# Eight-core cross and causal attention with two expert stages: zeros taken from a standing tile, three pauses in the weight fetches, and another order of the cross attention's step

## Chip, cores and metric

One Trainium2 chip, eight cores, each with two of the sixteen sequences and a copy of all weights. The metric is the device time in microseconds of the slowest core for one execution.

## What is computed

```python
x = x + L0_xattn(_layernorm(x), ctx, ctx, gamma)        # 8 heads over channels, softmax
x = x + L0_ffn(_layernorm(x), ...)                      # 16 experts, top 4, clipped gated units
x = x + L1_xattn(_layernorm(x), ctx, ...)               # see below
x = x + L1_ffn(_layernorm(x), ...)                      # causal attention, then 8 experts, top 2
# L1_xattn: layer norm; q, qx, k, v from inputs rounded to fp8 (weights with scales);
#   kx, vx from the context (w_kv_x); norms per head of q, k, qx, kx; 8 groups of 2 + 2 heads:
p = softmax(q @ k.T / sqrt(128)); o = p @ v             # own tokens, 128 keys
px = softmax(qx @ kx.T / sqrt(128)); ox = px @ vx       # context, 128 keys
out = fp8(concat(o, ox) / (smooth...)) @ wproj
```

## The kernel before, in words

Each core runs five stages in order: the first attention, sixteen expert steps (tag b), the cross attention (c), the causal attention (d) and sixteen half-expert steps (e). Every stage writes one list of operations per engine with `ticks`: in step t an engine issues, in the order of the `stages` list, operation f for unit t - lag; where a `tail` is given, the last units are issued in that written order instead. Semaphore waits tie the engines together. All engines work through their lists strictly in order.

**Weights.** Each chunk (two bf16 halves, 1024 to 1536 columns) is fetched in three moves: `load` (POOL, line 194) copies the upper half; `negate` (ACT, line 208) writes its negative into the lower; `lower` (POOL, line 217) adds the original by an accumulating transfer. `fetch(n)` is `lower(n)` and `load(n + 4)`. There are 16 slots; `w.used` counts chunks that PE is done with. In stage b step u fetches chunk 7 + u on POOL and negates 8 + u on ACT (lines 552 to 555 and 600 to 603). Chunks 0 to 15 are b, 16 to 19 the context heads' (x), 20 to 35 c, 36 to 43 d, 44 to 59 e. In c, d and e the tables `LOADS`, `LOWERS`, `NEGATES` name the chunks of each step.

**Between b and c.** PE fills eight banks with keys and values of the context (`ContextHeads.fill`, line 863), ACT evacuates them (line 872). `double_norm` does the layer norm: DVE variance, POOL root (line 937), DVE norm, PE transposes. `CrossTokens` makes four scaled versions of the tokens on ACT (line 1062), rounds them to fp8 on DVE, and splits them in two bf16 halves, the upper on ACT (line 1074), the lower on DVE (line 1094). POOL issues one fetch ahead of the root and three behind it; ACT's negations stand between the splits. At the head of the attention POOL writes a tile of zeros (line 1236), with which PE clears the bank of the output sums (line 1273).

**A step of the cross attention** (unit u = one group of heads of one sequence, 16 units): PE projects queries (`project_q`), then keys and values (`project_kv`, both line 1315); ACT evacuates both (1411, 1418) and negates a chunk; DVE takes statistics (1481, 1491, 1499); POOL the roots (1249); DVE normalises (1507). One step later PE transposes them (`turn_qk`, 1328) and ACT evacuates them with scales (`evac_qk`, 1438, four instructions). Then come PE's scores (1339), DVE's minimum (1532), ACT's exponentials (1427), DVE's reciprocal (1539), POOL's scaling (1229), PE's transposes (`turn_prob`, 1348), ACT's evacuation (`evac_prob`, 1451), PE's `weighted` products (1359), DVE's smoothing and five rounding operations (1546, 991 to 995) and PE's `out_proj` (1374). Only one bank holds projected queries, one the projected keys and values; `project_q(u)` waits for `evac_q(u - 1)`. `weighted(u)` waits for `evac_prob(u)` (`probT_ok`) and for DVE's reading of the product before.

Of the kernel before, what the change touches and what calls it, by code (L numbers as in the profile page):

```python
# [17 lines left out]
P = 128  # L18
# [118 lines left out]
class Weights:  # L137
# [11 lines left out]

    LOADS = {  # L150
        "c": {**{u: [31 + u] for u in range(5)}, **{u: [27 + u] for u in range(9, 16)}},
# [4 lines left out]
        "c": {**{u: [27 + u] for u in range(9)}, 13: [36], 14: [37], 15: [38]},  # L156
# [4 lines left out]
        "c": {**{u: [28 + u] for u in range(8)}, 11: [36], 12: [37], 13: [38], 14: [39], 15: [40]},  # L161
# [49 lines left out]
    def lower(self, pool, n):  # L211

        r, (s, cols) = n % self.RING, self.cols(n)
        pool.wait_ge(self.negated, n + 1)
        if n >= self.RING:
            pool.wait_ge(self.lower_in[r], 16 * (n // self.RING))
        pool.dma_start(self.parts[1][:, s, cols], self.chunks[n], accum_op=ALU.add).then_inc(self.lower_in[r], 16)  # L217

# [259 lines left out]
def moe(k: Kernel, w: Weights, m: Moe, buf: MoeBuffers, scope, src, src_ok, out=None, beside=None):  # L478
# [58 lines left out]
    @block.gpsimd  # L537
    def _(pool):
        if rms:
            pool.memset(mv[:], 0.0).then_inc(consts, 1)  # L540
            w.planned(pool, tag, -1)
        else:
            w.fetch(pool, w.BEFORE - 1)
        for g in range(B):
            pool.wait_ge(var_ok, g + 1)
            pool.tensor_tensor(rstd[:, g:g + 1], var[:, g:g + 1], k.half[:, 0:1], ALU.pow).then_inc(rstd_ok, 1)
        pool.memset(logit[:], -BIG).then_inc(consts, 1)
        pool.memset(taken[:], -BIG).then_inc(consts, 1)
        if m.clipped:
            pool.memset(wT[:], 0.0).then_inc(zeroed, 1)  # L550

        def fetch(u):
            if m.clipped:
                w.fetch(pool, w.BEFORE + u)
            else:
                w.planned(pool, tag, u)
        ticks(STEPS, [(0, fetch)])

    @block.scalar
    def _(act):  # L560
# [39 lines left out]
        def negate(u):  # L600
            if m.clipped:
                w.negate(act, w.BEFORE + u + 1)
            else:
                w.negate_planned(act, tag, u)
# [233 lines left out]
class ContextHeads:  # L838
# [40 lines left out]
    def after_moe(self):  # L879

        w, FIRST = self.w, self.FIRST

        @self.k.block.tensor
        def _(pe):
            self.fill(pe, 3)
            self.fill(pe, 4)

        @self.k.block.scalar
        def _(act):
            for f in range(5):  # L890
                self.evacuate(act, f)

# [7 lines left out]
    def fetch(self, pool, i):  # L900
        self.w.fetch(pool, self.FIRST + i + self.w.BEFORE)

    def negate(self, act, i):
        self.w.negate(act, self.FIRST + i + self.w.BEFORE + 1)
# [6 lines left out]
def double_norm(k: Kernel, w: Weights, tag, first, second, scope, src_ok, heads=None):  # L911
# [18 lines left out]
    def _(pool):  # L930
        if heads:
            heads.fetch(pool, 0)
        else:
            w.planned(pool, tag, -1)
# [5 lines left out]
        if heads:  # L940
            for i in range(1, heads.CHUNKS):
                heads.fetch(pool, i)
# [92 lines left out]
class CrossTokens:  # L1035
# [5 lines left out]
    def __init__(self, k: Kernel, w: Weights, scope, buf, src_ok, heads):  # L1041
# [14 lines left out]
        def _(act):  # L1056
# [11 lines left out]
            for v in range(KINDS):  # L1068
                if v == N:
                    heads.negate(act, 0)  # L1070
                    heads.negate(act, 1)
# [4 lines left out]
            heads.negate(act, 2)  # L1076
# [79 lines left out]
def attention(k: Kernel, w: Weights, form, t, scope, target, heads=None):  # L1156
# [21 lines left out]
    zeros = sb("zeros", [P, B * D], BF16)  # L1178
# [10 lines left out]
    consts = k.sem(f"{tag}a_consts")  # L1189
# [25 lines left out]
    CONSTS = 1 if cross else 4  # L1215
# [19 lines left out]
    def _(pool):  # L1235
        pool.memset(zeros[:], 0.0).then_inc(consts, 1)
        if not cross:
            pool.tensor_copy(identb[:], ident[:]).then_inc(consts, 1)
            pool.memset(mask[:], 0.0).then_inc(consts, 1)
            pool.wait_ge(consts, 3)  # L1240
# [27 lines left out]
    def _(pe):  # L1268
        pe.wait_ge(consts, CONSTS)
        if cross:  # L1270
            pe.wait_ge(heads.out, heads.FILLS)

        zeroed = pe.matmul(F, zeros[:, 0:P], zeros[:], start=True, stop=True, skip_group_check=True)
# [107 lines left out]
        if cross:  # L1381
            stages = [(0, project_q), (0, project_kv), (1, turn_qk), (2, scores), (3, turn_prob), (4, weighted),
                      (6, out_proj)]
            tail = [(scores, 1), (turn_qk, 0), (out_proj, 5), (weighted, 3), (turn_prob, 2), (scores, 0),
                    (turn_prob, 1), (weighted, 2), (out_proj, 4), (out_proj, 3), (weighted, 1), (turn_prob, 0),
                    (out_proj, 2), (weighted, 0), (out_proj, 1), (out_proj, 0)]
# [9 lines left out]
    def _(act):  # L1396
# [64 lines left out]
        if cross:  # L1461
            stages = [(0, evac_q), (0, evac_kv), (0, negate), (1, evac_qk), (2, exps), (3, evac_prob)]
            tail = [(exps, 1), (evac_qk, 0), (evac_prob, 2), (evac_prob, 1), (exps, 0), (evac_prob, 0)]
# [7 lines left out]
    def _(dve):  # L1471
# [93 lines left out]
        if cross:  # L1565
            rounding_steps = [smoothed] + [rounds(i) for i in range(len(ROUND_FP8))]
            stages = [(1, normed), (3, reciprocal), (5, rounding_steps[0]), (0, statistics(0)), (5, rounding_steps[1]),
                      (0, statistics(1)), (5, rounding_steps[2]), (0, aggregate), (5, rounding_steps[3]),
                      (0, variance), (2, minimum), (5, rounding_steps[4]), (5, rounding_steps[5])]
            rounded = lambda n: [(f, n) for f in rounding_steps]  # L1570
            tail = [(normed, 0), (reciprocal, 2), (minimum, 1), *rounded(4), (reciprocal, 1), *rounded(3)[:4],
                    (minimum, 0), *rounded(3)[4:], *rounded(2)[:4], (reciprocal, 0), *rounded(2)[4:], *rounded(1),
                    *rounded(0)]
# [108 lines left out]
```

## Time and profile before

| | us |
|---|---|
| median of 3 runs | 410.15 (408.91 to 411.06) |
| the profiled execution's own time | 407.54 |
| its span, slowest core (core 1) | 405.8 |
| spans of the eight cores | 400.8 to 405.8 |
| busy PE, DVE, ACT, POOL in the span | 356.2, 283.5, 250.3, 170.3 |

Stages of core 1: first attention to about 50, experts b to 127, norm and tokens to 145, cross attention to 261, causal attention to 332, experts e to the end. A line of a timeline is one instruction, or some alike: its start from the beginning of the span, its length (of the group), engine, line, operation, what it writes and reads, and in brackets how long the engine idled before it and what ended that. An instruction's length includes its latency, so on one engine the next can start before it ends; times from one start to the next are the better measure of work.

### The profile page before, as it was taken

To read this page: it belongs to the slowest core of one execution; us is meant where nothing else is said; L and a number is where in the kernel's file an instruction comes from. 1 tells how busy PE (TensorE), PEld (TensorE's weight loads), DVE (VectorE), ACT (ScalarE), POOL (GpSimd) and SP (SyncE) were. 2 spreads that over 40 slices of the span, in tenths; PEclk is the share of its full clock that TensorE was granted. 3 is DMA by queue.
4 is the path that set the end of the run, shared out by engine and by line. 5 is a ranking of instruction groups with operands and counts; after the bars stand their busy time and mean duration, and the time that the engine had idled before them with its cause. 6 is when DMAs were issued, how large, how long until landed. Compare 5 with 4: busy or idle time off the path is not lost.

```text
span 405.8 us, 7886 instructions; the slowest of 8 cores (400.8 to 405.8 us)
## 1 busy us (share of the span) xinstructions
PE 356.2 (88%) x2696; PEld 279.7 (69%) x2696; DVE 283.5 (70%) x862; ACT 250.3 (62%) x586; POOL 170.3 (42%) x232
## 2 busy tenths in 40 slices
PE   7999989999899265889999988778699869999996
PEld 3665468887775155778889876445576737888885
DVE  3899578989895726789999999663365645444444
ACT  1765457654564946999879985055787735763331
POOL 4878724423242245555545653366425430410000
PEclk9999999999999868999999999899699998999999
DMA  5999999999999399983443572919999857898000
GB/s 95 144 139 141 150 154 154 152 154 156 154 162 159 48 137 155 139 112 45 60 66 59 81 96 43 118 16 132 151 157 150 120 87 113 119 152 120 2 0 28
DMA packets 20952, 44.81 MB, mean 110 GB/s; under 512 B 4384, under 2 KB 5424, under 8 KB 20912
## 3 DMA queue, kind: packets, MB, share of 16 engines
q0 software_dynamic: 17280, 43.00, 75.4%
q1 hardware_dynamic: 3488, 1.05, 1.3%
q8 instruction: 22, 0.36, 0.3%
q10 hardware_dynamic: 144, 0.26, 0.2%
q14 instruction: 18, 0.15, 0.1%
HBM read 87.03 MB, written 0.26 MB: 215 GB/s over the span
## 4 chain that ended last, share of the span: by engine, by line
PE 35%; DVE 20%; issue 16%; POOL 13%; DMA 11%; ACT 3%; DVEq 0%; POOLq 0%; ACTq 0%
PE ps L638 13%; DMA w_lower<-in_b_w 7%; PE ps L675 5%; POOL ca_rstd L1249 5%; DVE ca_nq L1507 4%; DVE ca_stats L1481 3%; PE ps L1374 3%; POOL w_lower L217 3%; DMA w_upper<-in_e_w 3%; PE ps L424 3%; PE ps L1315 2%; POOL w_upper L194 2%; PE ps L1339 2%; DVE ca_y L1546 2%; POOL a_prob L308 2%
## 5 line engine op out<-in xcount | busy, mean ns | idle before, releaser
L638 PE MATMUL ps<-m_XT,w_upper 128*128 128x256 bf16 x512 | 86.9, 275 | 0.5 <-DVE m_XT L729 0.5
L208 ACT ACTIVATE w_lower<-w_upper 128x1536 bf16<-128x1536 bf16 (+2 forms) x52 | 70.0, 1357 | 24.3 <-DMA w_upper<-in_x_w 9.3
L638 PE MATMUL ps<-m_XT,w_lower 128*128 128x256 bf16 x256 | 70.4, 275 | 0.0
L638 PEld LDWEIGHTS ps<-m_XT,w_upper 128*128 128x128 bf16 x512 | 50.4, 99 | 7.4 <-DVE m_XT L729 1.1
L675 PE MATMUL ps<-w_upper,m_hT 128*128 128x256 bf16 x256 | 43.6, 272 | 2.8 <-DVE x L824 2.6
L1315 PE MATMUL ps<-w_upper,ct_xs 128*128 128x256 bf16 (+1 forms) x256 | 35.6, 255 | 0.0
L675 PE MATMUL ps<-w_lower,m_hT 128*128 128x256 bf16 x128 | 34.9, 272 | 0.0
L803 DVE TENSOR_TENSOR m_hT<-m_hid,m_hT 128x512 bf16<-128x512 f32 x32 | 22.1, 690 | 16.6 <-ACT m_hT L599 16.5
L1438 ACT ACTIVATE ca_qk<-ps,cs_hw 128x256 f32<-128x256 f32 (+1 forms) x64 | 27.9, 539 | 5.4 <-PE ps L1328 5.4
L1229 POOL TENSOR_TENSOR ca_prob<-ca_prob,ca_rsum 128x512 f32<-128x512 f32 x16 | 16.8, 1050 | 33.3 <-DVE ca_rsum L1539 33.3
L1249 POOL TENSOR_TENSOR ca_rstd<-ca_var,half 128x6 f32<-128x6 f32 x16 | 22.0, 1376 | 18.8 <-DVE ca_var L1499 18.8
L217 POOL DMA_DIRECT2D w_lower<-in_e_w x16 | 14.2, 889 | 37.2 <-ACT w_lower L208 37.2
L675 PEld LDWEIGHTS ps<-w_upper,m_hT 128*128 128x128 bf16 x256 | 24.6, 98 | 7.6 <-DVE m_hT L803 2.7
L1315 PE MATMUL ps<-w_lower,ct_xs 128*128 128x256 bf16 (+1 forms) x128 | 29.5, 254 | 0.0
L638 PEld LDWEIGHTS ps<-m_XT,w_lower 128*128 128x128 bf16 x256 | 25.3, 99 | 3.2
L798 DVE TENSOR_TENSOR m_hid<-ps,m_sig 128x512 f32<-128x512 f32 x16 | 11.1, 692 | 23.1 <-ACT m_sig L591 23.1
L1427 ACT ACTIVATE ca_prob<-ps,ca_nmax 128x128 f32<-128x128 f32 x64 | 22.8, 379 | 7.1 <-DVE ca_nmax L1532 6.6
L1315 PEld LDWEIGHTS ps<-w_upper,ct_xs 128*128 128x128 bf16 x256 | 24.1, 102 | 2.8 <-issue 0.2
L217 POOL DMA_DIRECT2D w_lower<-in_b_w x16 | 14.2, 890 | 27.7 <-ACT w_lower L208 26.6
L599 ACT ACTIVATE m_hT<-m_hid 128x512 bf16<-128x512 f32 x32 | 19.9, 621 | 9.4 <-DVE m_hid L798 7.0
L591 ACT ACTIVATE m_sig<-ps 128x512 f32<-128x512 f32 x16 | 9.6, 597 | 24.3 <-PE ps L638 24.1
L1257 POOL TENSOR_TENSOR da_nq<-da_ra,da_rb 128x512 f32<-128x512 f32 (+1 forms) x16 | 14.5, 966 | 22.4 <-DVE da_rb L1523 22.4
(234 smaller groups left out, 958.2 us busy)
## 6 DMA issues: line engine op xcount, KB each, us to landing
w_upper<-in_b_w POOLq DMA_DIRECT2D x16, 384.0 KB, 10.7
w_lower<-in_b_w POOLq DMA_DIRECT2D x16, 384.0 KB, 11.9
w_upper<-in_e_w POOLq DMA_DIRECT2D x16, 384.0 KB, 10.6
w_lower<-in_e_w POOLq DMA_DIRECT2D x16, 384.0 KB, 10.2
w_upper<-in_c_w POOLq DMA_DIRECT2D x16, 320.0 KB, 12.8
w_lower<-in_c_w POOLq DMA_DIRECT2D x16, 320.0 KB, 10.0
w_upper<-in_d_w POOLq DMA_DIRECT2D x4, 384.0 KB, 7.5
w_lower<-in_d_w POOLq DMA_DIRECT2D x4, 384.0 KB, 7.2
```

The costliest lines, as they stand in the source:

```text
L208: act.activation(self.parts[1][:, s, cols], self.parts[0][:, s, cols], ACT.Copy, scale=-1.0).then_inc(self.negated, 1)
L217: pool.dma_start(self.parts[1][:, s, cols], self.chunks[n], accum_op=ALU.add).then_inc(self.lower_in[r], 16)
L599: act.activation(hT[:, s, 0].rearrange("p f t -> p (f t)"), hid[:, s, :], ACT.Copy).then_inc(h_hi, 1)
L638: mm = pe.matmul(GU[:, 2 * (u % 2) + half, blocks(f)], w.part(a, FIRST + u, at, at + P), XT[:, b, ch, :], start=(ch == 0 and (a, b) == PRO ...
L675: mm = pe.matmul(OUT[:, e % 2 * B + t, 0:D], hT[:, u % 2, b, f, t * P:(t + 1) * P], w.part(a, FIRST + u, at, at + D), start=(part == 0 and ...
L803: dve.tensor_tensor(hT[:, s, 1].rearrange("p f t -> p (f t)"), hid[:, s, :], hT[:, s, 0].rearrange("p f t -> p (f t)"), ALU.subtract).then ...
L1229: eng.tensor_tensor(prob[:, p], prob[:, p], rsum[:, p, :, None].to_broadcast([P, 4, P]), ALU.mult).then_inc(p_ok, 1)
L1249: pool.tensor_tensor(rstd[:, p, :], var[:, p, :], k.half[:, 0:NH], ALU.pow).then_inc(rstd_ok, 1)
L1315: mm = pe.matmul(QKV[:, bank, lo * P:hi * P], tokens(which, xpart, ch, b), weights, start=(ch == 0 and (wpart, xpart) == PRODUCTS[0]), sto ...
L1427: ins = act.activation(prob[:, p, h, :], S[:, h * P:(h + 1) * P], ACT.Exp, bias=nmax[:, p, h:h + 1], scale=-1.0, accum_out=sums[:, p, h:h ...
L1438: ins = act.activation(qk[:, p, a:b, :].rearrange("p h d -> p (h d)"), TQ[:, a // 4, a % 4 * P:(a % 4 + b - a) * P], ACT.Identity, bias=hw ...
L1507: ins = dve.tensor_scalar(nq[:, p, h, :], source(u, h), mv[:, p, h, 0:1], rstd[:, p, h:h + 1], ALU.subtract, ALU.mult)
```

## The change

Stage b skips fetch and negation in steps 4, 9 and 14, so that each later chunk comes up to three steps later; the three chunks' moves are taken up behind it. `double_norm` then issues two fetches ahead of the root instead of one, two negations move between the evacuations of the context heads, and one remains between the splits. The tables of c carry three chunks more (loads in steps 0 to 7, lower halves in 0 to 11, negations in 0 to 10). The zeros of both attentions are read from `k.still`, a tile that DVE clears at the very start; the causal attention's three other constants stay. In the cross attention PE issues `weighted` in the third step, last, instead of in the fourth, and `out_proj` in the fifth instead of the sixth, ahead of it; ACT issues `evac_prob` ahead of `exps`; DVE rounds in the fourth step instead of the fifth; the tails follow.

```diff
+    PAUSES = (4, 9, 14)
     LOADS:
-        "c": {**{u: [31 + u] for u in range(5)}, **{u: [27 + u] for u in range(9, 16)}},
+        "c": {**{u: [28 + u] for u in range(8)}, **{u: [27 + u] for u in range(9, 16)}},
     LOWERS:
-        "c": {**{u: [27 + u] for u in range(9)}, 13: [36], 14: [37], 15: [38]},
+        "c": {**{u: [24 + u] for u in range(12)}, 13: [36], 14: [37], 15: [38]},
     NEGATES:
-        "c": {**{u: [28 + u] for u in range(8)}, 11: [36], 12: [37], 13: [38], 14: [39], 15: [40]},
+        "c": {**{u: [25 + u] for u in range(11)}, 11: [36], 12: [37], 13: [38], 14: [39], 15: [40]},
...
+    def turn(self, u):
+        return u - sum(p < u for p in self.PAUSES)
...
         def fetch(u):
             if m.clipped:
-                w.fetch(pool, w.BEFORE + u)
+                if u not in w.PAUSES:
+                    w.fetch(pool, w.BEFORE + w.turn(u))
...
         def negate(u):
             if m.clipped:
-                w.negate(act, w.BEFORE + u + 1)
+                if u not in w.PAUSES:
+                    w.negate(act, w.BEFORE + w.turn(u) + 1)
...
             for f in range(5):
                 self.evacuate(act, f)
+                if f in (1, 3):
+                    self.negate(act, f // 2)
...
     def fetch(self, pool, i):
-        self.w.fetch(pool, self.FIRST + i + self.w.BEFORE)
+        self.w.fetch(pool, self.FIRST + i + self.w.BEFORE - len(self.w.PAUSES))
     def negate(self, act, i):
-        self.w.negate(act, self.FIRST + i + self.w.BEFORE + 1)
+        self.w.negate(act, self.FIRST + i + self.w.BEFORE + 1 - len(self.w.PAUSES))
...
             heads.fetch(pool, 0)
+            heads.fetch(pool, 1)
...
-            for i in range(1, heads.CHUNKS):
+            for i in range(2, heads.CHUNKS):
                 heads.fetch(pool, i)
...
                 if v == N:
-                    heads.negate(act, 0)
-                    heads.negate(act, 1)
+                    heads.negate(act, 2)
...
-            heads.negate(act, 2)
             heads.negate(act, 3)
...
-        pool.memset(zeros[:], 0.0).then_inc(consts, 1)
...
-        pe.wait_ge(consts, CONSTS)
         if cross:
             pe.wait_ge(heads.out, heads.FILLS)
-
-        zeroed = pe.matmul(F, zeros[:, 0:P], zeros[:], start=True, stop=True, skip_group_check=True)
+        else:
+            pe.wait_ge(consts, CONSTS)
+
+        zeroed = pe.matmul(F, k.still[:, 0:P], k.still[:], start=True, stop=True, skip_group_check=True)
...
-            stages = [(0, project_q), (0, project_kv), (1, turn_qk), (2, scores), (3, turn_prob), (4, weighted),
-                      (6, out_proj)]
-            tail = [(scores, 1), (turn_qk, 0), (out_proj, 5), (weighted, 3), (turn_prob, 2), (scores, 0),
-                    (turn_prob, 1), (weighted, 2), (out_proj, 4), (out_proj, 3), (weighted, 1), (turn_prob, 0),
-                    (out_proj, 2), (weighted, 0), (out_proj, 1), (out_proj, 0)]
+            stages = [(0, project_q), (0, project_kv), (1, turn_qk), (2, scores), (3, turn_prob), (5, out_proj),
+                      (3, weighted)]
+            tail = [(scores, 1), (turn_qk, 0), (turn_prob, 2), (out_proj, 4), (weighted, 2), (scores, 0),
+                    (turn_prob, 1), (out_proj, 3), (weighted, 1), (turn_prob, 0), (out_proj, 2), (weighted, 0),
+                    (out_proj, 1), (out_proj, 0)]
...
-            stages = [(0, evac_q), (0, evac_kv), (0, negate), (1, evac_qk), (2, exps), (3, evac_prob)]
-            tail = [(exps, 1), (evac_qk, 0), (evac_prob, 2), (evac_prob, 1), (exps, 0), (evac_prob, 0)]
+            stages = [(0, evac_q), (0, evac_kv), (0, negate), (1, evac_qk), (3, evac_prob), (2, exps)]
+            tail = [(exps, 1), (evac_qk, 0), (evac_prob, 2), (exps, 0), (evac_prob, 1), (evac_prob, 0)]
...
-            stages = [(1, normed), (3, reciprocal), (5, rounding_steps[0]), (0, statistics(0)), (5, rounding_steps[1]),
-                      (0, statistics(1)), (5, rounding_steps[2]), (0, aggregate), (5, rounding_steps[3]),
-                      (0, variance), (2, minimum), (5, rounding_steps[4]), (5, rounding_steps[5])]
+            stages = [(1, normed), (3, reciprocal), (4, rounding_steps[0]), (0, statistics(0)), (4, rounding_steps[1]),
+                      (0, statistics(1)), (4, rounding_steps[2]), (0, aggregate), (4, rounding_steps[3]),
+                      (0, variance), (2, minimum), (4, rounding_steps[4]), (4, rounding_steps[5])]
-            tail = [(normed, 0), (reciprocal, 2), (minimum, 1), *rounded(4), (reciprocal, 1), *rounded(3)[:4],
-                    (minimum, 0), *rounded(3)[4:], *rounded(2)[:4], (reciprocal, 0), *rounded(2)[4:], *rounded(1),
-                    *rounded(0)]
+            tail = [(normed, 0), (reciprocal, 2), (minimum, 1), *rounded(3)[:4], (reciprocal, 1), *rounded(3)[4:],
+                    (minimum, 0), *rounded(2)[:4], (reciprocal, 0), *rounded(2)[4:], *rounded(1), *rounded(0)]
```

## Rows read from the trace of the kernel before

**Rows 1.** Timeline of DVE in the first expert stage: start, length, line, shapes
```profile
83.88 0.88 DVE L771 TENSOR_SCALAR m_gate<-ps,s_b_bias 128x256 f32<-128x256 f32 x2 [0.29 <-PE ps L638]
...
87.81 0.88 DVE L771 TENSOR_SCALAR m_gate<-ps,s_b_bias 128x256 f32<-128x256 f32 x2 [0.29 <-PE ps L638]
...
117.98 0.88 DVE L771 TENSOR_SCALAR m_gate<-ps,s_b_bias 128x256 f32<-128x256 f32 x2
```

**Rows 2.** Waits from 75 to 147 us: total, times, longest
```profile
ACT w_lower L208 <- DMA w_upper<-in_x_w: 9.3, 4, 2.9
```

**Rows 3.** Timelines of POOL, DVE, ACT and PE before the cross attention
```profile
128.82 0.72 POOL L937 TENSOR_TENSOR cn_rstd<-cn_var,half 128x2 f32<-128x2 f32 x1 [4.78 <-DVE cn_var L955]
...
140.93 1.68 DVE L1094 SCALAR_TENSOR_TENSOR ct_xs<-ct_xq,cs_scale,ct_xs 128x256 bf16<-128x256 bf16 x4 [0.97 <-ACT ct_xs L1074]
...
141.60 2.41 ACT L208 ACTIVATE w_lower<-w_upper 128x1280 bf16<-128x1280 bf16 x2
...
148.46 0.60 ACT L1411 ACTIVATE ca_qs<-ps 128x512 f32<-128x512 f32 x1 [4.45 <-PE ps L1315]
...
145.20 0.58 PE L1273 MATMUL ps<-ca_zeros 128*128 128x512 bf16 x1 [10.50 <-POOL ca_zeros L1236]
```

**Rows 4.** Windows: length, busy PE, PEld, DVE, ACT, POOL, clock, DMA share, GB/s
```profile
180.00:240.00 60.00, 58.34 (x535) 52.49 (x532) 58.75 (x271) 53.13 (x157) 33.01 (x34) 1.00 0.51 68
...
260.00:264.00 4.00, 4.00 (x16) 1.74 (x15) 2.55 (x9) 0.00 (x0) 1.31 (x2) 0.72 1.07 163
```

**Rows 5.** DMA issues: KB each, median us to landing
```profile
w_lower<-in_c_w POOLq DMA_DIRECT2D x16, 320.0 KB, 10.0
```

**Rows 6.** Timeline of PE at the start of the causal attention
```profile
266.21 0.39 PE L1273 MATMUL ps<-da_zeros 128*128 128x512 bf16 x1 [0.68 <-POOL da_mask L1241]
```

**Rows 7.** Timelines of ACT and PE: evacuated probabilities and weighted products, in the tail
```profile
253.64 0.60 ACT L1451 ACTIVATE ca_probT<-ps 128x512 f32<-128x512 f32 x1 [2.95 <-PE ps L1348]
...
244.60 0.67 PE L1359 MATMUL ps<-ca_probT,ca_kv 128*128 128x256 f32 x2
...
245.53 0.60 PE L1348 MATMUL ps<-ident,ca_prob 128*128 128x128 f32 x4
...
254.31 0.68 PE L1359 MATMUL ps<-ca_probT,ca_kv 128*128 128x256 f32 x2
```

**Rows 8.** Timelines of ACT and PE in the steps of the cross attention
```profile
168.72 0.42 ACT L1427 ACTIVATE ca_prob<-ps,ca_nmax 128x128 f32<-128x128 f32 x1
...
171.04 0.48 ACT L1418 ACTIVATE ca_kv<-ps 128x256 f32<-128x256 f32 x1
...
172.47 1.83 ACT L1438 ACTIVATE ca_qk<-ps,cs_hw 128x256 f32<-128x256 f32 x4
...
174.05 0.50 ACT L1427 ACTIVATE ca_prob<-ps,ca_nmax 128x128 f32<-128x128 f32 x1
...
212.83 0.39 ACT L1418 ACTIVATE ca_kv<-ps 128x256 f32<-128x256 f32 x1
...
238.48 1.71 ACT L1438 ACTIVATE ca_qk<-ps,cs_hw 128x256 f32<-128x256 f32 x4
...
210.65 0.38 PE L1315 MATMUL ps<-w_upper,ct_xs 128*128 128x256 bf16 x2
```

**Rows 9.** Timelines of ACT, DVE and PE in the tail of the cross attention
```profile
240.35 0.37 ACT L1427 ACTIVATE ca_prob<-ps,ca_nmax 128x128 f32<-128x128 f32 x1
...
243.89 0.37 ACT L1427 ACTIVATE ca_prob<-ps,ca_nmax 128x128 f32<-128x128 f32 x1 [1.55 <-DVE ca_nmax L1532]
...
245.28 1.73 ACT L1438 ACTIVATE ca_qk<-ps,cs_hw 128x256 f32<-128x256 f32 x4
...
256.05 0.69 DVE L1546 TENSOR_TENSOR ca_y<-ps,cs_smooth_inv 128x512 bf16<-128x512 f32 x1
...
242.00 1.13 PE L1339 MATMUL ps<-ca_qk 128*128 128x128 f32 x8 [1.18 <-ACT ca_prob L1427]
...
258.70 0.34 PE L1374 MATMUL ps<-w_upper,ca_cat 128*128 128x256 bf16 x1 [1.65 <-DVE ca_cat L995]
```

More of the change, by code:

```diff
@@ L1177, in attention @@
     cat = sb("cat", [P, 2, 1 if cross else 2, 4, P], BF16)
-    zeros = sb("zeros", [P, B * D], BF16)
     QKV, TQ, S, PT, O, F = ps[:, 0:2, :], ps[:, 2:4, :], ps[:, 4, :], ps[:, 5, :], ps[:, 6, :], ps[:, 7, :]
@@ L1188, in attention @@
     value_of = lambda u, j: (of_x, of_ctx)[j](u, 1) if cross else v[:, u % RINGV, j, :]
-    consts = k.sem(f"{tag}a_consts")
+    consts = None if cross else k.sem(f"{tag}a_consts")
     (proj_q, proj_k, nq_dve, nq_pool, tq_ok, qk_ok, s_ok, min_ok, exp_ok, recip_ok, p_ok, turn_ok, probT_ok, o_ok, cat_ok,
@@ L1214, in attention @@
         o_free = cat_ok
-    CONSTS = 1 if cross else 4
+    CONSTS = 3
     EARLY = 0 if cross else 1
@@ L1239, in _ @@
             pool.memset(mask[:], 0.0).then_inc(consts, 1)
-            pool.wait_ge(consts, 3)
+            pool.wait_ge(consts, 2)
             pool.affine_select(out=mask[:], in_=mask[:], compare_op=ALU.is_ge, fill=BIG, base=0,
```

## The prediction

> **What bounds the kernel now.** I read the page's slices first, then windows over each stage, then the waits inside a stage, then the timelines of one step. Three places matter.
>
> In the first expert stage ACT waits for transfers. A step of PE takes 87.81 - 83.88 = 3.93 us while nothing is late, but the seven steps from there to 117.98 take 30.17 us, 2.66 more than seven times 3.93 [rows 1]. ACT stands before negating chunks that are needed only stages later, 9.3 us in four waits on the context weights alone [rows 2], and the step's own copy of the hidden values is queued behind that.
>
> Between the norm of the cross attention and its first projection PE stands 10.50 us, and what ends it is the memset of the zeros on POOL [rows 3], which is issued behind four fetches. The ends of the other inputs are in the same group: the last split of the tokens ends on DVE at 140.93 + 1.68 = 142.61, and ACT negates two chunks until 144.0 before it can take the first projection.
>
> In the cross attention DVE is the bound: from 180 to 240 it is busy 58.75 of 60 us, with PE's clock at 1.00 throughout [rows 4], and it works back to back in steps of close to 6.0 us.
>
> **Paused fetches.** Three of sixteen steps of the expert stage issue no fetch and no negation. The order and the sizes of the transfers stay, so what each has ahead of it in the queue stays; only ACT asks for a chunk up to three steps (11.8 us) later, and the four waits of at most 2.9 us [rows 2] should go. Steps return to 3.93: **-2.66**. It cannot be more, as PE and DVE have no room in a step of 3.93, and not below 0 unless the queue runs dry. The last expert's lower half lags two steps more behind the count; a lower half of such chunks lands a median 10.0 us after its issue [rows 5], and with five steps (19.7 us) of lead left that is covered. What was taken out returns elsewhere: two negations stand between evacuations of the context heads, and POOL waits for one of them before the norm's root. POOL idled 4.78 us ahead of that root [rows 3], so one negation of 1.2 us fits: 0. The third lands in steps 8 to 10 of the cross attention, which had no negation.
>
> **Zeros at hand.** PE no longer waits for POOL; ACT is next. Its split of the last tokens ends at 141.60 [rows 3], which moves to 138.94 with the expert stage. Then it negates one chunk instead of two (2.41 / 2 = 1.2) and takes the first projection at 140.15 instead of 148.46: 8.31 earlier, of which 2.66 are counted, so **-5.65**. DVE's split ends by then at 139.95, and PE has done the projection. Bounds: 0, if weights arrive late, and -5.65 - 1.2 if the negation were hidden. In the causal attention the memset of the same zeros (0.6 us) goes too; PE waited 0.68 us there for the mask [rows 6], but by the order of DVE's work the tokens that it multiplies next are ready only some 0.5 us later. I take 0, bounds 0 and -0.68.
>
> **The new order of the step.** DVE's work per step is unchanged, and so is PE's and nearly ACT's. What changes is who waits for whom. PE now ends step t with the weighted products of unit t-3, and they need ACT's evacuation of that unit's transposed probabilities from the same step. ACT does it behind evacuation of keys and values, negation and the four scaled copies of unit t-1; and it can only evacuate keys and values when PE has projected them, which PE does behind the weighted products of step t-1. That is a closed ring through two queues. Before, weighted products were a step behind their evacuation, and the ring was open. Its length: probabilities' evacuation to the start of weighted products 254.31 - 253.64 = 0.67 [rows 7]; the products 245.53 - 244.60 = 0.93 [rows 7] (0.06 less where they do not start from a wait); start of the projections to ACT's evacuation of keys and values 212.83 - 210.65 = 2.18 [rows 8]; that and the negation 172.47 - 171.04 = 1.43; the scaled copies 174.05 - 172.47 = 1.58 [rows 8]. Sum 6.79 us, over DVE's 6.0. The exponentials, transposes, scores and output products all fit inside it, so nothing shortens it. It first holds after step 3, when there are probabilities, and then for twelve steps: 81.5 us. Before, the same stretch, from 168.72 to the end of the copies of step 15 at 238.48 + 1.58 = 240.06, took 71.34 [rows 8]. **+10.1**, bounds +9.4 (with those 0.06 off in each step) and +10.9 (with 0.06 more in each). The chunks of the last five steps have other widths, on average nearly the same.
>
> **The tail.** From the end of the copies of step 15, T, the chain runs: evacuation about 0.5; exponentials to scores 242.00 - 240.35 = 1.65; scores to the next exponentials 1.89; those to copies 1.39; copies 1.58; evacuation to weighted 0.67; weighted 0.93; scores to exponentials 1.89; 1.39 to the evacuation; 0.67 and 0.93 for weighted; then, 0.1 later, two roundings and the last product at 258.70 - 256.05 = 2.65 each [rows 7, 9]. T + 18.9, where it was 258.70 - 240.06 = 18.64: **+0.3**. One stage less, but again an evacuation stands between two scores.
>
> **Sum.** -2.66 - 5.65 + 10.1 + 0.3 = +2.1 us. What follows (causal attention, second expert stage) starts from an empty transfer queue in both and only shifts. The profiled execution is 407.54 us, 2.6 below the median of 410.15; it would become 409.6, and the median **412.3 us**, 0.5% slower. 0.5%, which is 2.05 us, is about what a measurement of this kernel can tell from no change, so this lies on the edge.
>
> **Rivals.**
> (a) The ring does not decide, and a step stays at 6.0. For it: DVE is 98% busy [rows 4] and keeps its work, and every other engine has room. By the Trainium skill (Perfetto Trace Analysis, Identifying the Most-Contended Engine) the engine of highest occupancy is what to improve, so reordering the others' work would leave the pace; the trace agrees that DVE is that engine before the change, and a ring of 6.79 would make the measured rows, not the occupancy, decide. Place: PE's wait ahead of weighted products. It stays on this side as long as the five pieces of the ring add to under 6.0, and decides from there. Then twelve steps take 72.0 for 71.34: -2.66 - 5.65 + 0.7 + 0.3 = -7.3, **402.8 us**. Against it: each piece is a row, and I find no second buffer or order that lets PE pass. Chance 0.19.
> (b) PE's clock drops to its lower level. In the tail before, PE stood 1.65 us ahead of the last product [rows 9], and the clock over 260 to 264 was 0.72 [rows 4], part of the time at 1.2 GHz. In the new tail PE has some 2.9 us of work from T + 2.15 and then stands about 2.6 until the next weighted products. At half clock those (0.93), the scores (1.13 [rows 9]) and the next weighted products (0.93) double: +3.0, **415.3 us**. The Trainium skill (TensorE: Matmul & The Clock Gate, A second HAM failure mode: psum-queue depth-cycling) tells of a kernel whose frequent short idles between groups of matmuls made the clock swing to and fro. In the ring PE, busy 58.34 of 60 us now, would stand 1.0 us in each step; if one step in four were at half clock, 0.93 + 2.18 doubles three times, +9.3, 421.6. No row here shows a swing with gaps of that size. Chance 0.12 for the tail, 0.02 for the ring.
> (c) The zeros are at hand but the first projection waits for weights or tokens: the ring's loss stays and up to 5.65 does not come, **up to 418 us**. For it: two lower halves that were there long before are now issued in the last expert step and behind the second evacuation of the context heads. Against it: both are issued over 10.0 us [rows 5] ahead of the projection, by an estimate from the order of ACT's work. Chance 0.05.
> (d) The pauses let the queue run dry, or steps stay long for another reason: +2.66, 415.0. Chance 0.04.
>
> **How the numbers follow.** Forecast 0.58, with a range of its own of 410.3 to 414.5: the ring's bounds, 1.2 at the start, and some 0.7 of spread in a median. Of it 0.31 lies within 0.5% and 0.27 above. With (a) on the faster side and (b), (c), (d) on the slower: faster 0.20, same 0.31, slower 0.49. The range from 402.5 to 416 reaches over (a) to the forecast, (d) and the tail of (b); it leaves out (c), the ring of (b) and the outer half of (a)'s spread, some 0.17.
>
> **What would show it.** Per step in the changed trace: the start of ACT's evacuation of probabilities should repeat every 6.8 us from step 4 to 15, PE should idle about 1 us ahead of the weighted products, released by ACT's evacuation, and DVE should have gaps. ACT's first evacuation of the projection should start at about 140.2, ACT's waits in the expert stage be gone, and its last step start at about 115.3. If the step is 6.0 or less, the ring was wrong, and with it the sign. If it is 6.8 but the end is off by over 2 us, one of start, clock or tail was mis-sized.

## The result, and the profile of the changed kernel

| | before | after |
|---|---|---|
| median, us (taken in turn) | 409.75 (6 runs) | 413.26 (6 runs) |
| ratio of times | 1 | 1.0081, 95% interval 1.006 to 1.0103 |
| the profiled execution, us | 407.54 | 413.31 |
| span of its slowest core, us | 405.8 | 411.5 (core 4) |

The change makes the kernel 0.8% slower. One of the six executions after took 433.93 us in a slower state of the chip, with a lower clock on one die, and the ratio leaves it out. To see where, I cut each profiled execution at the same marks on all eight cores and took the median of the cores (us). The marks are starts of instructions: DVE's gate of the first and last expert step, ACT's first evacuation of projected queries, the fourth and the sixteenth step's evacuation of probabilities (units 0 and 12), and DVE's update of x that ends the cross attention.

| stretch | before | after | difference | forecast |
|---|---|---|---|---|
| expert steps 1 to 16 | 59.11 | 57.41 | -1.7 | -2.66 |
| last expert step to first evacuation | 30.70 | 24.77 | -5.9 | -5.65 |
| from there to the copies of step 4 | 19.98 | 19.86 | -0.1 | 0 |
| twelve steps with probabilities | 71.63 | 83.20 | +11.6 | +10.1 |
| tail, to the update of x | 19.43 | 20.89 | +1.5 | +0.3 |
| causal attention to the second expert stage | 70.85 | 71.09 | +0.2 | 0 |

(In the old order the evacuation stands behind the exponentials, 1.37 us later; the marks of before are moved by that. The forecast counted from T, the end of the copies. In the last step of before the exponentials start another 0.3 us behind T, so from T the twelve steps are 71.34 before and +11.9, the tail 19.73 and +1.2.) The differences add to +5.5. The two profiled executions differ by 5.8, the medians of whole runs by only 3.5, because the profiled execution of before was 2.2 us under its median.

**A step of the cross attention.** First ACT's timeline, core 4, the evacuation of probabilities in four steps running, and the pieces between the first two of them; the number in brackets is how long the engine stood, and what released it:

```profile
192.85 0.61 ACT L1459 ACTIVATE ca_probT<-ps 128x512 f32<-128x512 f32 x1
...
199.68 0.62 ACT L1459 ACTIVATE ca_probT<-ps 128x512 f32<-128x512 f32 x1
...
202.83 0.60 ACT L1419 ACTIVATE ca_qs<-ps 128x512 f32<-128x512 f32 x1 [1.14 <-PE ps L1323]
203.50 0.38 ACT L1426 ACTIVATE ca_kv<-ps 128x256 f32<-128x256 f32 x1
203.78 1.26 ACT L210 ACTIVATE w_lower<-w_upper 128x1280 bf16<-128x1280 bf16 x1
204.94 1.71 ACT L1446 ACTIVATE ca_qk<-ps,cs_hw 128x256 f32<-128x256 f32 x4
206.52 0.62 ACT L1459 ACTIVATE ca_probT<-ps 128x512 f32<-128x512 f32 x1
...
213.36 0.61 ACT L1459 ACTIVATE ca_probT<-ps 128x512 f32<-128x512 f32 x1
```

PE and DVE in the same step:

```profile
200.35 0.70 PE L1367 MATMUL ps<-ca_probT,ca_kv 128*128 128x256 f32 x2 [0.86 <-ACT ca_probT L1459]
...
201.32 0.38 PE L1323 MATMUL ps<-w_upper,ct_xs 128*128 128x256 bf16 x2
...
203.46 0.87 DVE L1489 BATCH_NORM_STATS2 ca_stats<-ca_qs 128x6 f32<-128x128 f32 x4 [0.73 <-ACT ca_qs L1419]
```

Read it round the ring. Evacuation at 199.68; PE, standing 0.86 us for it, starts the weighted products 0.67 later at 200.35; 0.97 later the projections at 201.32; 2.18 later ACT evacuates keys and values at 203.50; 1.44 for that and the negation; 1.58 for the copies; and the next evacuation is at 206.52. Sum 6.84 us, and 6.84 is also the distance of the starts. In the last steps it alternates between 7.05 (chunks of 1536 columns) and 6.63 (1024). All three engines stand once in a step, each for another one.

Windows: length, busy PE, PEld, DVE, ACT, POOL, granted clock, DMA share, GB/s. The first answers to [rows 4]:

```profile
180.00:240.00 60.00, 52.88 (x481) 46.99 (x482) 52.12 (x239) 49.12 (x141) 31.55 (x33) 1.00 0.63 88
```

DVE was 98% busy there and is 87% now; PE was 97% and is 88%; at full clock no engine is the bound any more. The waits from 165 to 240 us (total, times, longest) say the same:

```profile
ACT ca_qs L1419 <- PE ps L1323: 14.0, 11, 2.6
PEld ps L1367 <- ACT ca_probT L1459: 12.5, 10, 2.0
DVE ca_stats L1489 <- ACT ca_qs L1419: 10.0, 11, 2.2
PE ps L1367 <- ACT ca_probT L1459: 9.7, 10, 1.7
```

**Expert stage.** The page shows ACT's negations waiting for second-stage chunks only; the waits of [rows 2] are gone (of all eight cores, two still wait once for a chunk of this stage, 0.4 and 1.2 us), and DVE's gate comes every 3.93 us to the end (answers to [rows 1]):

```profile
110.55 0.88 DVE L779 TENSOR_SCALAR m_gate<-ps,s_b_bias 128x256 f32<-128x256 f32 x2 [0.29 <-PE ps L646]
114.48 0.88 DVE L779 TENSOR_SCALAR m_gate<-ps,s_b_bias 128x256 f32<-128x256 f32 x2 [0.29 <-PE ps L646]
```

**Start of the cross attention** (answers to [rows 3]): PE clears its bank early and then waits only for tokens; ACT reaches the projection behind one negation without standing:

```profile
136.68 0.38 PE L1281 MATMUL ps<-still 128*128 128x512 bf16 x1 [1.57 <-ACT x_kv L880]
138.40 0.59 PE L1323 MATMUL ps<-w_upper,ct_xs 128*128 128x256 bf16 x2 [1.34 <-DVE ct_xs L1103]
...
142.01 1.25 ACT L210 ACTIVATE w_lower<-w_upper 128x1280 bf16<-128x1280 bf16 x1
143.17 0.57 ACT L1419 ACTIVATE ca_qs<-ps 128x512 f32<-128x512 f32 x1
```

**The clock.** In all eight cores PE stands 2.03 us ahead of the first weighted products of the step of unit 0 (2.02 to 2.04). In four of them the distance to the next evacuation is 6.87 to 6.89; in the other four, core 4 among them, 8.5. There the next projections run slow, and ACT stands for them. Timeline of PE and ACT, then the window over 166 to 180:

```profile
164.50 0.70 PE L1367 MATMUL ps<-ca_probT,ca_kv 128*128 128x256 f32 x2 [2.03 <-ACT ca_probT L1459]
...
166.30 0.64 PE L1323 MATMUL ps<-w_upper,ct_xs 128*128 128x256 bf16 x2
...
168.47 0.60 ACT L1419 ACTIVATE ca_qs<-ps 128x512 f32<-128x512 f32 x1 [2.63 <-PE ps L1323]
```

```profile
166.00:180.00 14.00, 11.40 (x97) 9.78 (x96) 10.64 (x50) 10.08 (x27) 7.74 (x8) 0.90 0.71 99
```

The pair of projections is 0.64 us where it is 0.38 at clock 1.00, and 0.90 over 14 us means that 2.8 of them went by at half (1.2 instead of 2.4 GHz).

### The profile page after: what moved, and what is told of

Same layout as the page of the kernel before. It is cut to its first block, busy times and chain, and to the rows that moved or that the text cites. A ratio compares the mean times of both kernels' runs of the same rounds, so it can differ in the third digit from the quotient of the medians.

```text
span 411.5 us, 7884 instructions; the slowest of 8 cores (408.1 to 411.5 us)
## 1 busy us (share of the span) xinstructions
PE 355.5 (86%) x2696; PEld 277.3 (67%) x2696; DVE 283.2 (69%) x862; ACT 250.9 (61%) x586; POOL 169.5 (41%) x230
## 4 chain that ended last, share of the span: by engine, by line
PE 43%; issue 20%; ACT 13%; POOL 10%; DVE 8%; DMA 4%; SPq 1%; DVEq 0%; POOLq 0%; ACTq 0%
PE ps L646 13%; PE ps L1323 9%; PE ps L683 5%; ACT ca_qk L1446 5%; PE ps L1367 5%; POOL w_upper L196 4%; DMA w_upper<-in_e_w 3%; PE ps L1382 3%; POOL w_lower L219 2%; ACT w_lower L210 2%; ACT ca_probT L1459 2%; POOL a_prob L314 2%; PE ps L452 2%; PE ps L1347 2%; PE ps L430 2%
## 5 line engine op out<-in xcount | busy, mean ns | idle before, releaser
L646 PE MATMUL ps<-m_XT,w_upper 128*128 128x256 bf16 x512 | 85.5, 273 | 0.5 <-DVE m_XT L737 0.5
L1323 PE MATMUL ps<-w_upper,ct_xs 128*128 128x256 bf16 (+1 forms) x256 | 38.0, 264 | 3.1 <-DVE ct_xs L1103 2.8
L1323 PE MATMUL ps<-w_lower,ct_xs 128*128 128x256 bf16 (+1 forms) x128 | 30.8, 263 | 0.0
L1367 PE MATMUL ps<-ca_probT,ca_kv 128*128 128x256 f32 x32 | 11.2, 430 | 17.4 <-ACT ca_probT L1459 17.4
```

The source lines that it names most:

```text
L646: mm = pe.matmul(GU[:, 2 * (u % 2) + half, blocks(f)], w.part(a, FIRST + u, at, at + P), XT[:, b, ch, :], start=(ch == 0 and (a, b) == PRO ...
L1323: mm = pe.matmul(QKV[:, bank, lo * P:hi * P], tokens(which, xpart, ch, b), weights, start=(ch == 0 and (wpart, xpart) == PRODUCTS[0]), sto ...
L1367: mm = pe.matmul(O[:, j * n * P:(j + 1) * n * P], value_of(u, j), probT[:, u % 2, j * n:(j + 1) * n, :].rearrange("p h q -> p (h q)"), sta ...
```

## Experiments

Theory: the new order closes a ring ACT, PE, ACT of 6.84 us; zeros and pauses gain as forecast and the ring takes more than all of it. Rival: the order is harmless, and the loss comes from the transfers or the clock. The first four kernels take the change apart. The ratio is always to the kernel before, run beside each (its median is 406.98 us for E1 to E4, 406.97 for E5 to E8, 409.52 for E9 and E10), while the expectations in us count from 409.75; so ratios are the better comparison.

**E1, the old order in the changed kernel.**

```diff
-            stages = [(0, project_q), (0, project_kv), (1, turn_qk), (2, scores), (3, turn_prob), (5, out_proj),
-                      (3, weighted)]
+            stages = [(0, project_q), (0, project_kv), (1, turn_qk), (2, scores), (3, turn_prob), (4, weighted),
+                      (6, out_proj)]
```

(and the lists of ACT and DVE and the three tails as before; zeros and pauses stay)

> The changed kernel with the cross attention's step in the old order (weighted products in the fourth step, output products in the sixth, rounding in the fifth, old tails); pauses and zeros stay. Ring theory: the step returns from 6.84 to about 6.0 us, the tail loses its 0.6 to 1.2; what is left is the gain of the expert stage (1.7 on the median core) and of the start (5.9) and 0.4 from a better clock: about 401.8 us. Rival, the fetches and negations that the pauses push into steps 0 to 10 lengthen the step: it stays near 6.8 in those steps, time 410 or more. Rival, the clock: PE's loss comes from lower clock after the start, then the old order keeps most of it too, 410 or more.

Measured: 400.55 us, ratio to before 0.9832 (0.9796 to 0.9867). Steps are back at 5.98 to 6.01 us, twelve take 71.62, the tail is as before, expert stage 57.41 and start 24.77 as in the changed kernel. The evacuations of units 0 and 12 in core 4 are 71.61 us apart, where they were 83.98 in the changed kernel:

```profile
163.50 0.68 ACT L1459 ACTIVATE ca_probT<-ps 128x512 f32<-128x512 f32 x1
...
235.11 0.61 ACT L1459 ACTIVATE ca_probT<-ps 128x512 f32<-128x512 f32 x1
```

The whole loss sits in the order. A second time, beside E5 to E7:

> The changed kernel with the old order once more, on this chip beside the two repaired orders: ratio 0.983 as before, step 5.97. If the shorter lag of the new order were worth anything in itself, the repaired orders would be below this one; by the tail worked out they are 0.6 to 1.2 us above it.

Measured: 399.99 us, 0.9825 (0.98 to 0.985); twelve steps 71.62.

**E2, the new order alone,** in the kernel of before.

> The kernel before with the new order alone. Ring theory: steps 4 to 7 and 11 to 15, which carry a negation on ACT, take 6.8 us, and steps 8 to 10, which carry none here, take 1.2 less in the ring (5.7) and so DVE's 6.0. Nine steps by 0.87 and a tail longer by 0.6: 409.75 + 8.4 = 418.2 us. Rival, the pushed fetches are the cause: no step longer than 6.0, about 409 us.

Measured: 419.15 us, ratio 1.0295 (1.0264 to 1.0326), 12 us slower. This kernel has no negation in steps 8 to 10, and its evacuations show the ring losing that piece in just those steps (6.84, then 6.07 three times, then longer again):

```profile
187.78 0.61 ACT L1451 ACTIVATE ca_probT<-ps 128x512 f32<-128x512 f32 x1
194.62 0.62 ACT L1451 ACTIVATE ca_probT<-ps 128x512 f32<-128x512 f32 x1
200.69 0.61 ACT L1451 ACTIVATE ca_probT<-ps 128x512 f32<-128x512 f32 x1
206.77 0.61 ACT L1451 ACTIVATE ca_probT<-ps 128x512 f32<-128x512 f32 x1
212.84 0.61 ACT L1451 ACTIVATE ca_probT<-ps 128x512 f32<-128x512 f32 x1
219.88 0.62 ACT L1451 ACTIVATE ca_probT<-ps 128x512 f32<-128x512 f32 x1
```

Twelve steps take 80.04, +8.4 where +7.8 was expected; the time of the run is longer by some 4 us more. 2.5 of them are in the tail, where 0.6 was expected: it is 2.5 longer than before, 1.1 longer than the changed kernel's. There PE, after the same stand, runs at half clock in all eight cores (core 0 below; in core 6 the clock falls only 0.7 us after the products start):

```profile
254.96 1.22 PE L1359 MATMUL ps<-ca_probT,ca_kv 128*128 128x256 f32 x2 [2.46 <-ACT ca_probT L1451]
...
256.83 1.81 PE L1339 MATMUL ps<-ca_qk 128*128 128x128 f32 x8
```

```profile
256.00:260.00 4.00, 3.94 (x23) 3.39 (x21) 1.29 (x3) 0.60 (x3) 0.00 (x0) 0.70 0.02 4
```

The same place in the changed kernel, without a drop (core 4, as in five more):

```profile
255.46 0.70 PE L1367 MATMUL ps<-ca_probT,ca_kv 128*128 128x256 f32 x2 [2.45 <-ACT ca_probT L1459]
...
256.43 1.05 PE L1347 MATMUL ps<-ca_qk 128*128 128x128 f32 x8
```

```profile
256.00:260.00 4.00, 2.79 (x23) 2.38 (x21) 2.38 (x7) 1.75 (x9) 0.00 (x0) 1.00 0.00 0
```

In cores 3 and 6 of the changed kernel the clock falls too, 1.1 to 1.2 us after the products start, and the scores behind them are slow (core 3):

```profile
253.45 1.76 PE L1347 MATMUL ps<-ca_qk 128*128 128x128 f32 x8
```

```profile
253.00:258.00 5.00, 4.47 (x23) 3.73 (x21) 2.65 (x7) 2.00 (x9) 0.23 (x1) 0.66 0.00 0
```

Another part is the slow first step, in two of eight cores (8.4 and 8.6 instead of 6.88), which were the two longest. The rest was not traced.

**E3, the zeros alone,** in the kernel of before (`k.still` instead of POOL's tile, no pauses, old order).

> The kernel before with the zeros from the standing tile alone. My theory of the start: PE no longer waits 10.5 us, and ACT, which negates two chunks until 144.0, takes the projection then instead of at 148.46: 4.4 less, 405.3 us. Rival, something else ends the wait (weights): 408 or more.

Measured: 405.25 us, 0.9939 (0.9912 to 0.9967), some 2.5 us less where 4.4 was expected. The first evacuation is 4.67 us earlier after the last expert step (26.03 for 30.70), but from there to the copies of step 4 it takes 22.94 where 21.35 was before (both in the old order): 1.6 is given back. ACT now arrives before the weights that it has to negate. Over the first steps it stands for them 4.4 to 6.6 us by core, in the kernel before at most 0.7 (core 1 of E3):

```profile
149.15 1.27 ACT L208 ACTIVATE w_lower<-w_upper 128x1280 bf16<-128x1280 bf16 x1 [2.77 <-DMA w_upper<-in_c_w]
...
153.67 1.27 ACT L208 ACTIVATE w_lower<-w_upper 128x1280 bf16<-128x1280 bf16 x1 [2.50 <-DMA w_upper<-in_c_w]
```

**E4, the pauses alone** (changed kernel with POOL's tile of zeros and the old order).

> The kernel before with the pauses and moved fetches and negations alone (old order, zeros written by POOL at the head of the attention). POOL's memset now stands behind a fetch whose negation is one earlier, and would end at about 141.2 on the scale on which ACT takes the first projection at 143.2: if so the zeros at hand add nothing to the pauses, and the time is that of the run with pauses and zeros in the old order, about 402 us. Rival, the zeros are still late: 4.4 to 5.9 us more, 406 to 408.

Measured: 401.95 us, 0.987 (0.9848 to 0.9892), 1.4 us over E1, where nothing was expected; the intervals of the two ratios overlap. The expert stage is 57.41 in every core; the stretch to the first evacuation falls by 4.2, to 26.50, although PE still stands for the zeros (core 1):

```profile
138.89 0.58 PE L1282 MATMUL ps<-ca_zeros 128*128 128x512 bf16 x1 [6.53 <-POOL ca_zeros L1245]
...
141.62 0.42 PE L1324 MATMUL ps<-w_lower,ct_xs 128*128 128x256 bf16 x1
...
142.16 0.60 ACT L1420 ACTIVATE ca_qs<-ps 128x512 f32<-128x512 f32 x1 [1.64 <-PE ps L1324]
```

POOL writes the tile behind fetches that wait for ACT's negations. By the order of the queues, with two of those negations moved forward between the evacuations of the context heads, POOL is through sooner: most of the start's gain comes from either edit, and the two overlap. What the zeros add to the pauses is 1.73 us (26.50 to 24.77): the wait that ACT still has here for projections behind PE's stand, some of which run at half clock (0.42 us where 0.27 is usual).

The next three change only ACT's part of the new order.

**E5, probabilities evacuated first.**

```diff
-            stages = [(0, evac_q), (0, evac_kv), (0, negate), (1, evac_qk), (3, evac_prob), (2, exps)]
+            stages = [(0, evac_q), (0, evac_kv), (0, negate), (3, evac_prob), (1, evac_qk), (2, exps)]
```

> The changed kernel with one pair swapped on ACT: the evacuation of the transposed probabilities ahead of the four scaled copies. Ring theory: it then waits for PE's transposes, 4.2 us after the start of the projections, and the ring is 4.2 + 0.67 + 0.93 = 5.8, under DVE's work: step 6.0 to 6.1, twelve steps 9 to 10 us less than in the changed kernel (82.3 to 84.0). Tail as in the changed kernel. Ratio to before about 0.985. Rival, PE's gap is not what sets the step (the lag of the weighted products as such, or the clock): step stays near 6.8, ratio 1.005 or more.

Measured: 403.07 us, 0.9903 (0.9879 to 0.9927). One exchange of neighbours in one engine's list takes 1.8% off the changed kernel; steps are 5.99 to 6.06 us, twelve 72.25, and ACT's evacuation now waits for PE's transposes instead of PE for it (core 1). The window shows DVE as the bound again, 98% busy:

```profile
196.84 0.60 ACT L1459 ACTIVATE ca_probT<-ps 128x512 f32<-128x512 f32 x1 [0.50 <-PE ps L1356]
202.84 0.60 ACT L1459 ACTIVATE ca_probT<-ps 128x512 f32<-128x512 f32 x1 [0.48 <-PE ps L1356]
```

```profile
180.00:230.00 50.00, 49.86 (x450) 44.19 (x449) 48.90 (x222) 46.07 (x137) 29.92 (x31) 1.00 0.76 99
```

The ratio expected was 0.985. The tail is 22.89 us where it was expected to stay at the changed kernel's 20.89. 1.6 of the 2.0 more are the copies, which now stand behind the mark, and in every core the clock falls somewhere in it.

**E6, the negation last.**

```diff
-            stages = [(0, evac_q), (0, evac_kv), (0, negate), (1, evac_qk), (3, evac_prob), (2, exps)]
+            stages = [(0, evac_q), (0, evac_kv), (1, evac_qk), (3, evac_prob), (2, exps), (0, negate)]
```

> The changed kernel with ACT's negation as the last operation of a step, behind the exponentials, instead of ahead of the scaled copies; same instructions. Ring theory: the ring loses exactly the negation, 6.84 - 1.16 = 5.7, so the step is DVE's 6.0; ratio about 0.985. Rival, ACT's work as a whole sets the step: moving changes nothing, 6.8, ratio 1.008.

Measured: 405.19 us, 0.994 (0.9917 to 0.9963), not 0.985; twelve steps 74.65, 6.22 each and not 6.0. The ring is shorter than DVE's step, yet something still costs 0.2 us. PE still stands for the evacuation (4.7 us in ten steps, by the row of its weight loads, from 165 to 230), and ACT's exponentials now stand for DVE's minimum:

```profile
ACT ca_prob L1435 <- DVE ca_nmax L1540: 5.6, 10, 0.6
PEld ps L1367 <- ACT ca_probT L1459: 4.7, 10, 1.2
```

That points to a second ring, which passes through DVE. I did not take it apart.

**E7, the ring made longer:** one copy of 128 columns to a spare tile ahead of ACT's evacuation of keys and values; **E10** has the same copy in the old order (E1's kernel), as a control.

```diff
+        spare = sb("spare", [P, STEPS, P])
...
+            act.activation(spare[:, u, :], ident[:], ACT.Copy)
             act.activation(kv[:, u % RINGV].rearrange("p h d -> p (h d)"), QKV[:, 1, 0:2 * P], ACT.Copy)\
```

> The changed kernel with one more instruction on ACT ahead of the evacuation of keys and values: a copy of 128 columns into a tile that nobody reads, about 0.25 us. It stands after ACT's wait for the projection of keys and values, so it lies in the ring. Ring theory: each of twelve steps 6.84 + 0.25 = 7.1, 3.0 us more than the changed kernel, ratio about 1.015. Rival, ACT idles 1.1 us a step and hides it: 6.84, ratio 1.008.

> The control to e7_ring_longer: the same extra copy of 128 columns on ACT ahead of each evacuation of keys and values, but in the old order of the step. Ring theory: in the old order no ring closes within a step, ACT has room (53 of 60 us busy before), DVE stays the bound, so a step stays at 5.97 us and twelve steps at 71.6; nothing is lost, ratio 0.983 as e1_old_order. Rival (any work added on ACT ahead of that evacuation delays DVE's statistics, in either order): +0.20 us in each step as in e7_ring_longer, +2.4 in twelve steps, 74.0, ratio 0.989.

Measured: E7 416.48 us, 1.0216 (1.0181 to 1.0251); E10 400.11 us, 0.9779 (0.9734 to 0.9824). E7's time is longer than the expected 1.015 by more than the ring's 2.4 us in twelve steps: in three cores, the slowest among them, the clock also fell in the tail (22.4 us for 20.3). E7's evacuations stand 7.04 apart, 0.20 more than in the changed kernel, the length of what was put in (ACT's start to start from the copy to the evacuation is 0.21): it comes through whole in every step. In E10 the same work costs nothing: twelve steps take 71.42, ACT being 97% busy. Timelines of ACT, core 4, E7 and then E10, and E10's window over 180 to 230:

```profile
197.61 0.62 ACT L1461 ACTIVATE ca_probT<-ps 128x512 f32<-128x512 f32 x1
204.65 0.62 ACT L1461 ACTIVATE ca_probT<-ps 128x512 f32<-128x512 f32 x1
```

```profile
197.73 0.61 ACT L1461 ACTIVATE ca_probT<-ps 128x512 f32<-128x512 f32 x1
203.71 0.61 ACT L1461 ACTIVATE ca_probT<-ps 128x512 f32<-128x512 f32 x1
```

```profile
180.00:230.00 50.00, 49.33 (x456) 44.41 (x454) 49.02 (x226) 48.60 (x141) 30.18 (x32) 1.00 0.77 102
```

**E9, E5 with the tail's evacuation moved too.**

```diff
-            tail = [(exps, 1), (evac_qk, 0), (evac_prob, 2), (exps, 0), (evac_prob, 1), (evac_prob, 0)]
+            tail = [(exps, 1), (evac_prob, 2), (evac_qk, 0), (exps, 0), (evac_prob, 1), (evac_prob, 0)]
```

> As e5_prob_first, and in ACT's tail the evacuation of unit 13's probabilities stands ahead of the four scaled copies of unit 15. In the tail of the changed kernel the weighted products of unit 13 waited 2.45 us for that evacuation, behind 1.58 us of copies, and the scores of unit 15 were queued behind them on PE. Theory (the tail is a chain through ACT's order too): the weighted products now lie beside the copies; the chain loses the 0.67 and 0.93 us of evacuation to products and gets 0.5 us of evacuation ahead of the copies, so the stretch from step 12 to the update of x is about 1.0 us shorter than e5_prob_first's 22.89, some 21.8, and the ratio to the kernel before about 0.988. A larger gain, 2 us or more, would mean that a lower clock in the tail went with the wait. Rival (the tail is bound by the exponentials and DVE's roundings): 22.9 as before, ratio 0.990.

Measured: 401.49 us, 0.9802 (0.9774 to 0.983); the stretch from unit 12's evacuation to the update of x is 21.69, 1.2 shorter than E5's. In half of the cores it is 21.0 to 21.5, in three 22.8, in one 21.9. The stand of 2.45 us ahead of the weighted products of unit 13 is gone, but PE stands 1.97 ahead of the scores before them, and in the cores with 22.8 those run at half clock. Core 0, with 21.0, where the clock falls only 1.3 us later, and core 1, with 22.8:

```profile
236.43 1.13 PE L1347 MATMUL ps<-ca_qk 128*128 128x128 f32 x8 [1.96 <-ACT ca_prob L1435]
```

```profile
237.59 2.05 PE L1347 MATMUL ps<-ca_qk 128*128 128x128 f32 x8 [1.97 <-ACT ca_prob L1435]
```

E1, E8 and E10 (old order) against E9 (new order without its rings) are 0.9832, 0.9825 and 0.9779 against 0.9802: with the ring and the stand in the tail gone, the new order is worth about what the old one is (beside each other, on one chip, E9 took 401.49 us and E10, with its extra copies, 400.11). The version to keep is E1: both of the other edits with the old order, 1.7% under the kernel of before and 2.5% under the changed one (0.9825 / 1.0081 = 0.975).

## Why the prediction came out as it did, step by step

- **Ring.** Forecast: 6.79 us in each of twelve steps, +10.1. Found: 6.84 and, from T as forecast, +11.9. The pieces were right to 0.01 but one: start of weighted products to start of projections is 0.97, not 0.93. That the ring decides, and not DVE's occupancy, is shown by four interventions: taking it out (E1, E5), shortening it where the kernel has no negation (E2), lengthening it (E7), and the same work outside a ring (E10). E6, which shortens it below DVE's step, leaves 0.2 us in a step unexplained. The rule cited from the Trainium skill (Perfetto Trace Analysis, Identifying the Most-Contended Engine) and rival (a) with it do not hold here: PE, the busiest engine, was busy 88% of the time, and the time followed an order in two queues. Twelve steps took 83.2 us for the forecast 81.5. What the sum lacked besides the 0.04 (0.6 us with rounding) is the first step, 1.7 in half of the cores, 0.8 in the median core, and some 0.3 in the last steps, where chunks of two widths alternate.
- **Clock.** I gave rival (b) 0.12 in the tail and 0.02 in the ring. In steady steps the ring kept the clock at 1.00 with stands of 0.86 each. But its first step, behind a stand of 2.03, fell to half clock in four of eight cores. So the ring's part of (b) came true in one step, not in one of four. The tail's part came true in the changed kernel late and small: behind the stand of 2.45 the clock fell in two cores, for 0.6 to 0.8 us (see the tail). It came in all eight cores of E2, in all six of E5 that had this stand, and in three of E7, at 2.1 us in E7 (22.4 for 20.3; forecast +3.0). The Trainium skill (TensorE: Matmul & The Clock Gate, A second HAM failure mode: psum-queue depth-cycling) tells of frequent short idles that make the clock swing; the trace does not show that for 0.86 us in each step, and shows single drops behind single stands of 1.65 us and more.
- **Tail.** Forecast +0.3, found +1.2 from T (+1.5 from the marks of the table). The chain came out 0.3 long, T + 19.21 to the first of the last output products in core 4 against the forecast 18.9. The rest is the clock. In cores 0, 4 and 7, where the granted clock stays 1.00, the tail is 20.3. In the five others, where it is 20.9 to 21.1, the clock falls once: in cores 3 and 6 behind the stand of 2.45 us (0.66 over 253 to 258), in cores 1, 2 and 5 behind one of 1.65 ahead of the last output product (0.57 or 0.58 over 264 to 268). The kernel before shows the same: 20.2 us in cores 1 and 7, whose clock is 0.66 over 258 to 263, and 19.43 in the six others.
- **Pauses.** Forecast -2.66, found -1.7: I read the slowest core. Before, the stage took 57.7 to 60.07 us by core, and 57.41 is the floor in all; core 1, the one in [rows 1], gains 2.66, the median core 1.7. E2 (57.4 to 59.1 by core) shows that the waits come and go from run to run with the fetches as before; with the pauses every kernel's median core took 57.41 or 57.42.
- **Start.** Forecast -5.65, found -5.93. The sum was right, its attribution was not. I put it down to the zeros alone; E4 gets 4.2 of it from the pauses, by the order of the queues because they also bring forward the negations that POOL's fetches, and behind them its memset, wait for. And E3 shows that zeros alone would have given back 1.6 to late weights, a reason why the two edits belong together. I had named late weights only as rival (c), for the changed kernel, where indeed they did not appear.
- **Causal attention.** Forecast 0: PE's stand before its bank is cleared went from 0.68 us in core 1, 0.9 in the others, to 0.34 in five cores, with the mask still releasing it, and to nothing in three. The stage's length did not move beyond its own spread (70.2 to 72.7 us by core).
- **Sum.** +2.1 forecast, +3.5 measured by medians of runs, +5.5 by the stretches of the median core. The terms missed by +1.7 (ring), +1.0 (pauses), +0.9 (tail) and -0.3 (start), 3.3 of the 3.4 between the forecast and the stretches. That the median of the runs, 413.26, lies only 1.0 from the forecast 412.3 is in part luck. The forecast put +2.1 on a profiled execution 2.6 us under its median and expected the same distance after; the profiled execution after was at its median. With +5.5 the same reckoning gives 415.7, outside the forecast's own range of 410.3 to 414.5. What made the other executions of before longer, no trace shows. The chances on the faster side add to 0.19, not 0.20, those on the slower side to 0.50, not 0.49.

## What to carry to other kernels

Before moving an operation a step nearer to its input, walk from it through the queues of all engines back to itself within one step: if the walk closes, and is longer than the busiest engine's work in a step, its length is the new step, whatever the busy shares say, and each piece can be read from the trace as a distance of starts. Then look in the other engine's list for the neighbour that can be passed: here one exchange on ACT (E5) returned the step from 6.84 to 6.02 us. Price an edit that removes a wait together with what that wait was hiding, here weights that were still in flight, and over all cores, not on the slowest.

## What was not expected of the hardware

The clock's answer to the same stand varies from core to core. Ahead of the first weighted products it fell behind 2.03 us in four of eight cores (the changed kernel), two (E2) and three (E6), and behind 2.23 in four (E7). In the tail, behind 2.45 us, it fell in two of eight (the changed kernel), three (E7), all six that had the stand (E5) and all eight (E2); behind 1.95 in one of eight (E6). It fell from 0.4 us before to 1.3 us after the end of the stand. Of the two cores of E9 shown above it fell in one as the scores began, in the other 1.3 us later, when they were done. In steps with a stand of 0.65 to 1.28 us in each (the changed kernel and E7, 170 to 240 us) it never fell in any core. PE's list of operations is the same in all of these kernels, so the length of the stand alone does not decide, and no run here shows what does. A drop cost 1.7 us in the ring. In the tail it cost 2.1 where it came at once, and 0.6 to 0.8 where it came late.
